# The last expert of the last group handled in two chunks of columns

### What does this kernel compute?

```python
x = x + conv(ln_c(x))                     # a mixer over the 256 tokens of each of 32 images, 64 channels
t = to_tokens(x)                          # 8192 tokens x 64
# the feed-forward part, on xf = ln_t(t):
gate_logits = xf @ Wg + bg
top_w, top_i = jax.lax.top_k(gate_logits, 2)
top_w = softmax(top_w)
w_dense = sum(one_hot(top_i, 8) * top_w[..., None], axis=1)
out = zeros_like(xf)
for e in range(8):
    h = gelu(xf @ W1[e] + b1[e], approximate=False)          # 64 -> 256
    out = out + w_dense[:, e:e + 1] * (h @ W2[e] + b2[e])    # 256 -> 64
t = t + out
```

### What does the change do?

The last expert of the last group is worked in two chunks of 256 columns: two products, two weighings, two adds, two pairs of transposes into two banks, two additions of x, two stores of two images each. Its second chunk's product goes to a bank of the first products. VectorE's order in the tail also differs: the add of expert 6 stands before the weighing of expert 7.

```diff
--- before.py
+++ after.py
@@ -228,6 +228,9 @@
         logits_p, wdt_p, sum_p = shared[1], shared[1], shared[1]
         z_p = [banks[1], banks[0]]
         y_p = [bank(4), bank(5)]
+        last_y = [y_p[(EXPERTS - 1) % 2], z_p[0]]
+        last_sum = [shared[1], shared[0]]
+        CHUNK = HALF // 2
 
         def upper(t):
 
@@ -326,8 +329,11 @@
                     store_gates(g + 1)
                     for e in range(5):
                         load_gates(g + 1, e)
-            store(GROUPS - 1)
-            sp.wait_ge(S["out_done"], 16 * GROUPS)
+            for part in range(2):
+                sp.wait_ge(S["out_ready"], GROUPS + part)
+                sp.dma_start(out_v[GROUPS - 1][:, part::2], by_image(flat(out_s))[:, part::2]
+                             ).then_inc(S["out_done"], 16)
+            sp.wait_ge(S["out_done"], 16 * (GROUPS + 1))
 
 
         @block.gpsimd
@@ -844,13 +850,36 @@
                 pe.wait_ge(S["acc_added"], added(g, EXPERTS - 1))
                 if g < GROUPS - 2:
                     pe.wait_ge(S["lg_ready"], g + 3)
-                elif g == GROUPS - 2:
+                else:
                     pe.wait_ge(S["wdt_sbuf"], GROUPS)
-                else:
-                    pe.wait_ge(S["out_ready"], g)
                 for q in range(TILES // 2):
                     ins = pe.transpose(sum_p[:, q * P:(q + 1) * P], acc[:, q * P:(q + 1) * P], ident[:, :])
                 ins.then_inc(S["flipped"], 1)
+
+            def last_second_product():
+
+                g, e = GROUPS - 1, EXPERTS - 1
+                pe.wait_ge(S["h_ready"], UNITS * GROUPS)
+                pe.wait_ge(S["wy_ready"], EXPERTS * g + e - 1)
+                for part in range(2):
+                    for c in range(HALVES * e, HALVES * (e + 1)):
+                        for k in range(2):
+                            ins = pe.matmul(last_y[part][k * C:(k + 1) * C, 0:CHUNK], w2_s[:, c, :],
+                                            h32[c % BUFS][:, k * HALF + part * CHUNK:k * HALF + (part + 1) * CHUNK],
+                                            start=(c == HALVES * e), stop=(c == HALVES * e + 1),
+                                            skip_group_check=True)
+                    ins.then_inc(S["mm2_done"], 1)
+
+            def last_flip_sum():
+
+                for part in range(2):
+                    pe.wait_ge(S["acc_added"], added(GROUPS - 1, EXPERTS - 1) + part)
+                    if part == 0:
+                        pe.wait_ge(S["out_ready"], GROUPS - 1)
+                    for q in range(2):
+                        ins = pe.transpose(last_sum[part][:, q * P:(q + 1) * P],
+                                           acc[:, part * CHUNK + q * P:part * CHUNK + (q + 1) * P], ident[:, :])
+                    ins.then_inc(S["flipped"], 1)
 
             pe.wait_ge(ident16_ready, 1)
 
@@ -921,9 +950,10 @@
                     if p == 7 and has(d):
                         transposes(d)
                 if g == GROUPS - 1:
-                    for e in range(EXPERTS - BEHIND, EXPERTS):
+                    for e in range(EXPERTS - BEHIND, EXPERTS - 1):
                         second_product(g, e)
-                    flip_sum(g)
+                    last_second_product()
+                    last_flip_sum()
 
             fill()
             turns(turn)
@@ -1199,6 +1229,38 @@
                 dve.tensor_tensor(flat(out_s).rearrange(by_half, k=2, c=C),
                                   sum_p.rearrange("p (q k c) -> p k q c", k=2, c=C),
                                   group_of(x1, g, TILES * C).rearrange(by_half, k=2, c=C),
+                                  ALU.add).then_inc(S["out_ready"], 1)
+
+            def weigh_last(part):
+
+                g, e = GROUPS - 1, EXPERTS - 1
+                cols = slice(part * CHUNK, (part + 1) * CHUNK)
+                dve.wait_ge(S["mm2_done"], EXPERTS * GROUPS + part)
+                dve.wait_ge(gb_loaded[e], 32 * GROUPS)
+                dve.wait_ge(S["acc_added"], added(g, e - WBUFS))
+                dve.scalar_tensor_tensor(out=wy[e % WBUFS][:, cols], in0=last_y[part][:, 0:CHUNK], scalar=b2_c[:, e:e + 1],
+                                         in1=gb[e][:, cols], op0=ALU.add, op1=ALU.mult).then_inc(S["wy_ready"], 1)
+
+            def add_last(part):
+
+                g, e = GROUPS - 1, EXPERTS - 1
+                cols = slice(part * CHUNK, (part + 1) * CHUNK)
+                dve.wait_ge(S["wy_ready"], EXPERTS * GROUPS + part)
+                dve.wait_ge(S["acc_added"], added(g, e - 1) + part)
+                dve.tensor_tensor(acc[:, cols], acc[:, cols], wy[e % WBUFS][:, cols],
+                                  ALU.add).then_inc(S["acc_added"], 1)
+
+            def add_last_x(part):
+
+                g = GROUPS - 1
+                dve.wait_ge(S["flipped"], GROUPS + part)
+                if part == 0:
+                    dve.wait_ge(S["out_done"], 16 * g)
+                by_half = "p (k q c) -> p q k c"
+                qs = slice(2 * part, 2 * part + 2)
+                dve.tensor_tensor(flat(out_s).rearrange(by_half, k=2, c=C)[:, qs],
+                                  last_sum[part][:, 0:CHUNK].rearrange("p (q k c) -> p q k c", k=2, c=C),
+                                  group_of(x1, g, TILES * C).rearrange(by_half, k=2, c=C)[:, qs],
                                   ALU.add).then_inc(S["out_ready"], 1)
 
             def fill():
@@ -1280,11 +1342,14 @@
                     if p == 7 and has(c):
                         scale_v(c)
                 if g == GROUPS - 1:
-                    for e in range(EXPERTS - BEHIND - 1, EXPERTS):
+                    for e in range(EXPERTS - BEHIND - 1, EXPERTS - 1):
                         weigh(g, e)
-                    for e in range(EXPERTS - LATE, EXPERTS):
-                        add_expert(dve, g, e)
-                    add_x(g)
+                    add_expert(dve, g, EXPERTS - 2)
+                    for part in range(2):
+                        weigh_last(part)
+                        add_last(part)
+                    for part in range(2):
+                        add_last_x(part)
 
             fill()
             turns(turn)
```

### Where does the old version spend its time?

One profiled execution on the slowest core, in us unless ns is written; L12 is line 12 of the kernel. 1 busy time (PEld: TensorE's weight loads), 2 busy tenths in 40 slices (PEclk: granted clock), 3 DMA queues, 4 the chain that ended last, 5 costly groups with the idle time before them and its releaser, 6 DMA issues.

```text
span 320.6 us, 6295 instructions
## 1 busy us (share of the span) xinstructions
PE 281.7 (88%) x2116; PEld 119.3 (37%) x2116; DVE 234.0 (73%) x717; ACT 216.5 (68%) x424; POOL 163.3 (51%) x131
## 2 busy tenths in 40 slices
PE   0585644899999999999999999999999999899992
PEld 0464432533343434433343335342434223233330
DVE  4878999479959897898969896978676465921224
ACT  1358443897879877787879786976667666567550
POOL 5454573425784089706981498327812681432070
PEclk9999855899999999999999999999999999999998
DMA  4591000065163014501440126101710163127011
GB/s 119 121 213 27 1 0 2 5 125 138 28 171 74 0 39 122 139 4 40 114 132 20 35 81 154 34 19 52 182 51 7 50 176 72 33 67 188 13 35 33
DMA packets 48048, 23.37 MB, mean 73 GB/s; under 512 B 6912, under 2 KB 47504, under 8 KB 48016
## 3 DMA queue, kind: packets, MB, share of 16 engines
q1 hardware_dynamic: 46816, 22.84, 28.6%
q10 hardware_dynamic: 1200, 0.13, 0.3%
HBM read 20.59 MB, written 2.36 MB: 72 GB/s over the span
## 4 chain that ended last, share of the span: by engine, by line
PE 65%; ACT 9%; DVE 9%; issue 5%; DVEq 0%; ACTq 0%
PE bank L816 30%; PE bank L802 23%; ACT h L587 5%; PE bank L773 3%; PE bank L717 2%; ACT L519 2%; PE bank L789 2%; PE bank L829 1%; DVE hw L1177 1%; DVE wd L1180 1%; PE bank L736 1%; DVE xc L961 1%; PE bank L744 1%; PE bank L852 1%; ACT L523 1%
## 5 line engine op out<-in xcount | busy, mean ns | idle before, releaser
L587 ACT ACTIVATE h<-bank,b_c 128x1024 f32<-128x1024 f32 x128 | 136.0, 1112 | 41.6 <-PE bank L802 40.9
L816 PE MATMUL bank<-h,w_s 128*64 128x512 f32 x512 | 123.5, 604 | 0.0
L1190 DVE SCALAR_TENSOR_TENSOR wy<-bank,b_c,gb 128x512 f32<-128x512 f32 x64 | 47.5, 746 | 46.6 <-PE bank L816 45.6
L802 PE MATMUL bank<-xt,w_hi 64*128 64x512 f16 x512 | 77.9, 383 | 1.3 <-ACT h L587 0.9
L262 POOL TENSOR_TENSOR acc<-acc,wy 128x512 f32<-128x512 f32 x46 | 65.6, 1427 | 15.4 <-DVE wy L1190 12.7
L262 POOL TENSOR_TENSOR acc<-wy 128x512 f32<-128x512 f32 x8 | 10.2, 1270 | 88.4 <-PE bank L852 81.8
L816 PEld LDWEIGHTS bank<-h,w_s 128*64 128x64 f32 x512 | 31.2, 136 | 52.9 <-issue 50.9
L802 PE MATMUL bank<-xt,w_lo 64*128 64x512 f16 x256 | 49.1, 380 | 0.0
L802 PEld LDWEIGHTS bank<-xt,w_hi 64*128 64x128 f16 x512 | 19.5, 95 | 44.5 <-ACT h L587 21.1
L939 DVE BATCH_NORM_STATS2 st<-x 128x6 f32<-128x64 f32 x128 | 17.7, 211 | 18.9 <-POOL x L391 14.9
L673 PE MATMUL bank<-ident,us 128*128 128x128 f16 x64 | 6.6, 264 | 17.2 <-POOL us L359 10.7
(11 more groups left out here) (126 smaller groups left out, 433.0 us busy)
## 6 DMA issues: line engine op xcount, KB each, us to landing
gb<-gates_dram SPq DMA_DIRECT2D x128, 128.0 KB, 4.7
out_dram<-out_s SPq DMA_DIRECT2D x8, 256.0 KB, 2.3
w<-in_L_ffn_W_dram SPq DMA_DIRECT2D x2, 512.0 KB, 6.2
x<-in_x_dram SPq DMA_DIRECT2D x2, 256.0 KB, 3.3
x<-in_x_dram SPq DMA_DIRECT2D x1, 512.0 KB, 4.4
w_s<-in_L_ffn_W_dram SPq DMA_DIRECT2D x1, 512.0 KB, 7.0
gates_dram<-wdt SPq DMA_DIRECT2D x8, 32.0 KB, 1.8
w_vbd<-in_L_conv_W_in_dram ACTq DMA_DIRECT2D x2, 36.0 KB, 3.1
```

The lines of the kernel that those rows point to most:

```text
L587: act.activation(h32[c % BUFS][:, :], z_p[c % 2][:, :], ACT.Gelu, bias=b1_c[:, c:c + 1], scale=1.0 / WSCALE).then_inc(S["h_ready"], 1)
L802: ins = pe.matmul(z_p[c % 2][:, k * HALF:(k + 1) * HALF], w[rows, c * P:(c + 1) * P], xt[g % 2][rows, part * HALF:(part + 1) * HALF], star ...
L816: ins = pe.matmul(y_p[e % 2][k * C:(k + 1) * C, :], w2_s[:, c, :], h32[c % BUFS][:, k * HALF:(k + 1) * HALF], start=(c == HALVES * e), sto ...
L1190: dve.scalar_tensor_tensor(out=wy[e % WBUFS][:, :], in0=y_p[e % 2], scalar=b2_c[:, e:e + 1], in1=gb[e][:, :], op0=ALU.add, op1=ALU.mult).t ...
```

### How long did it take before?

| | before |
|---|---|
| time, median of 3 runs | 322.25 us (321.29 to 322.34) |
| the profiled execution, its own time | 322.51 us |
| its span in the profile | 320.6 us |
| TensorE (PE) busy | 281.7 us, 88% |
| VectorE (DVE) busy | 234.0 us, 73% |
| ScalarE (ACT) busy | 216.5 us, 68% |
| GpSimd (POOL) busy | 163.3 us, 51% |

### Did it help?

The edit hardly moved the run time (-0.44%).

The changed kernel takes 320.65 us (median of 9 runs, 319.64 to 321.07) against 322.28 us for the kernel before (9 runs, 321.29 to 322.67). The ratio is 0.9956, 95% interval 0.9944 to 0.9968: faster by 0.44%, or 1.4 us; the two medians stand 1.6 us apart. The profiled execution took 320.95 us, with a span of 319.1 us.

The account below looks back on a forecast made before the run. It took VectorE as the limit of the tail: about 1.0 us from an earlier last store and 0.4 us from its halved bytes made -1.4 us, taken as -1.25, for 321.0 us, range 320.3 to 321.9.

Parts of the forecast that it names:

- The add of expert 6 taken off the path by its place in the queue: Tail, VectorE's gap before the last weighing: the add runs there at about 313.4 to 314.1, taking 0.7 us off the path.
- Half-width VectorE steps of 0.42 and 0.48 us: Tail, VectorE: 256 columns should take about 0.42 us against about 690 ns for 512, and a weighing about 0.48.
- The danger that the prediction named: Half-width instructions keep nearly 0.7 us and the second store waits for the first: about 322.9 us; slower by over 0.3%, chance 0.05.
- VectorE as the limit, with six half steps and 0.2 us of waits: Tail: from 314.1 VectorE has six half steps, 2.64 us, plus about 0.2 us of waiting, ending at 316.9.
- Waits for its own results: Tail, VectorE: about 0.2 us of waiting for its own results, on top of the six half steps.
- the second pair of transposes: Tail, TensorE: the second pair, 0.33 us, fits under the first addition of x.
- The second store, about 0.4 us: End of kernel: it moves half the bytes, saving about 0.4 us more if the first half is out of the way.
- The fear of two stores in one queue: End of kernel: a little allowed for the two stores sharing one queue, within the cut from -1.4 to -1.25 us.
- a sum of 1.4: Whole change: second store issued about 1.0 us earlier plus about 0.4 us for its halved bytes, -1.4 us.
- narrower matmuls: Tail, TensorE: a little allowed for narrower matmuls, within the cut from -1.4 to -1.25 us.
- the sum had 1.0: End of VectorE's work: the second store is issued about 1.0 us earlier than 317.9.

### Why was the prediction right in its sum, and where a step missed?

**The main cause.** The kernel became faster by 0.44%, about 1.4 us, because VectorE's idle time at the very end was filled. From the weighing of expert 6 to the issue of the last store, VectorE stood idle for 1.85 of 5.33 us before, and for 0.33 of 4.17 us after, though it had 0.36 us more to do: 1.16 us won. The rest, 0.42 us, is the last store, which moves 128 KB instead of 256. Counted from the start of the last second products, three steps make up the 1.58 us of the traces. With the add of expert 6 moved ahead of the last weighing, and nothing cut, the last addition of x came at 8.34 us instead of 9.01 (0.67 us). With all the chunks but one whole store it came at 7.84 us (0.50 more), and the end still followed 2.74 us later. With the store in two the end followed 2.31 us later (about 0.42 more). How the 0.50 us divide among the products, weighings, adds and transposes in chunks was not measured.

**The add of expert 6 taken off the path by its place in the queue, 0.7 us.** Right as a size: 0.67 us with that move alone. It isn't a gain that belongs to the order of the adds, though. With the chunks kept and the old order of adds put back, the last addition of x came only 0.13 us later than in the changed kernel. The chunks bring the first product early enough to fill the gap too; one of the two is nearly enough for it.

**Half-width VectorE steps of 0.42 and 0.48 us.** Right: 424 ns for the adds, 421 for the additions of x, 478 for the weighings, by the profile's groups. The 0.42 had been read off between 211 ns for 64 columns and 690 for 512, which belong to two different operations (a statistics instruction and an add), so that it fit so well was partly luck. The Trainium skill, "VectorE: DVE Perf Modes", section "The TRN2 errata — SBUF-src ops pay a fixed extra latency per instruction", gives (N + 151)/0.96 ns for an fp32 add of two tensors of N columns. The traces agree: it makes 691 ns for 512 columns, and as an estimate 424 for 256, where the adds took 693 and 424. The danger that the prediction named, half-width instructions of nearly full length, would have needed 0.7 us for each.

**VectorE as the limit, with six half steps and 0.2 us of waits, its work over at 316.9.** VectorE was the limit, but it was done 0.19 us sooner: counted from the start of the last second products, at 7.85 us where the forecast had 8.04. Two terms were off. Waits for its own results cost little: the chunk's add starts 0.03 us after its weighing has ended, and an independent instruction starts 0.08 us before its forerunner's shown end. And the second pair of transposes does not fit under the first addition of x, as the prediction had it; this is the step that missed. A pair took 0.44 us, not half of the four's 0.66, and it could start only when the second add had ended, at about 315.83 us, while that addition of x ran from 315.75 to 316.17. Even at 0.33 us it would have ended after it. VectorE then waited 0.20 us. That this is just what had been allowed for VectorE's own results is luck.

**The second store, about 0.4 us.** Right by the traces: 0.42 us, and it comes back in full there when the two stores are put together again. The times alone don't show it: with one store the median was 0.17 us higher, inside the noise. The fear of two stores in one queue came to nothing, as the first store's data had all but passed when the second's began: between the two the rate fell to 7 GB/s. The Trainium skill, "DMA: Bandwidth & Descriptors", section "Anatomy of one DMA — SWDGE (gpsimd) path", splits a transfer into a constant part of about 2 us, mostly completion, and a part that goes with the bytes. These stores go by the hardware queue, and the traces agree with such a split: half the bytes took the time from the last addition of x to the end from 2.73 to 2.31 us, and no more. If the time goes with the bytes beyond a constant, these two sizes put the constant at 1.89 us, an estimate.

**The total.** The forecast was 321.0 us, 1.25 us less than before, after some held back from a sum of 1.4 for narrower matmuls and the shared queue. Neither cost was seen: the chunked products end 5.39 us after the start of the run and the whole ones 5.37. The measured ratio makes it 1.4 us, with an interval from 1.0 to 1.8, and the two traces 1.58: 1.16 us up to the end of VectorE's work, where the sum had 1.0, and 0.42 for the store.

### What carries over to other kernels?

In the last microseconds of a kernel, where nothing else is left to overlap, look at the idle time of each engine in the final chain: cut the steps in two so that two engines work at once, and let only the last chunk's store stand at the end. "If Scalar/Vector aren't saturated, but are causing bubbles on other engines, breaking up instructions may allow work to be completed sooner", says the Trainium skill, "Perfetto Trace Analysis", section "Optimizing Scalar/DVE Operations"; here the chunks, with the old order of the adds, won 1.03 us up to the last addition of x for 0.35 us of extra VectorE work. First see whether work already queued behind a wait can go in front of it, since moving one add without any chunk won 0.67 us of the 1.58; and don't add up two gains that fill the same gap.

### What was not expected of the hardware?

Pairs of transposes take more than half of four: 0.44 us against 0.66. The ends of matmuls are modelled in the profile, but the next VectorE instruction bears it out: it starts 0.48 us after the first transpose of a pair, and 0.70 us after the first of the four. And the tail starts at a different time in each trace, 308.02 to 308.94 us over five kernels that are alike up to there, so gains of a few tenths of a microsecond at the end are read from a common event inside the traces and not from their spans.
